# Two passes over the inputs of a state-space recurrence, and its token rows moved inside SBUF

## What was changed

- The input stage runs in two passes. Pass one does all that needs silu for all 8 chunks and leaves the input of softplus in `dt` and x in `y`. Pass two does softplus, four chunks of exp and then four of ln, the product, the turning, and the moving. B is turned from the reduced rows, no longer computed by 8 small matmuls.
- Token rows go from SBUF to SBUF: 256 DMAs, each from 16 partitions (1088 bytes of each) to one partition; the recurrence stage finds them in place and loads only its constants and C.
- In the recurrence stage GpSimd makes the diagonals of B and C.
- The output stage has three input buffers, doubled `summed` and `gated`, and adds a chunk after the next one is gated.

```diff
-                    sp.wait_ge(sem("tok_copied"), TILES * c)
-                    rows = tok_rows[(c - 1) * CH:c * CH, :].rearrange("(j p) f -> p j f", p=P)
-                    sp.dma_start(rows, tok_sb[(c - 1) % 2][:, :, :]).then_inc(tok_stored[(c - 1) % 2], 16)
-            for stored in (kept_x, kept_z, c_stored, tok_stored):
-                for i in range(2):
...
+                sp.dma_start(chunk(kept[0], c), chunk(y, c)).then_inc(kept_x[c % 2], 16)
...
+            for c in range(NCH):
+                sp.wait_ge(sem("tok_copied"), 3 * c + 3)
+                for j in range(TILES):
+                    b, v = NB2 * c + j // 2, WINDOWS * (j % 2)
+                    for h in range(2):
+                        for p in range(4):
+                            r = 32 * p + 16 * h + b
+                            sp.dma_start(tok[r:r + 1, v:v + WINDOWS, :],
+                                         tok_sb[c % 2][4 * h + p:P:8, j, :]).then_inc(tok_moved[c % 2], 16)
...
+                sp.wait_ge(tok_moved[i], MOVES * NCH // 2)
...
+            def steps(c):
+                pe.wait_ge(sem("dtc_copied"), c + 1)
                 if c >= 1:
                     pe.wait_ge(sem("b_copied"), c)
                 for j in range(TILES):
-                    for k in range(HF):
-                        mm = pe.matmul(b_ps[:, j, :], x[:, k, j * P:(j + 1) * P], w_b[:, k, :], start=(k == 0), stop=(k == 1))
+                    mm = pe.transpose(b_ps[:, j, :], dtc[c % 2][R:R + NS, j * P:(j + 1) * P], consts["ident"][R:R + NS, R:R + NS])
...
-            def steps(c):
-                pe.wait_ge(sem("dtc_copied"), c + 1)
-                pe.wait_ge(sem("x_copied"), 2 * min(c + 2, NCH))
+                if c >= 1:
...
-                    pe.matmul(x_ps[k][:, :], w_dt[:, k, :], dtc[c % 2][0:R, :], start=True, stop=True).then_inc(sem("d_done"), 1)
+                    pe.matmul(d_ps[k][:, :, :, :].rearrange("p j k d -> p (j k d)"), w_dt[:, k, :], dtc[c % 2][0:R, :],
+                              start=True, stop=True).then_inc(sem("d_done"), 1)
...
                 pe.wait_ge(sem("dtx_ready"), c + 1)
-                for j in range(TILES):
...
+                if c == 0:
+                    pe.wait_ge(sem("stepped"), 2 * NCH)
+                for i in range(2):
+                    if c >= 1:
+                        pe.wait_ge(sem("tok_copied"), 3 * c - 1 + i)
+                    for j in range(2):
+                        for k in range(HF):
+                            a = c * CH + (2 * i + j) * P
+                            mm = pe.transpose(d_ps[i][:, j, k, :], y[:, k, a:a + P], consts["ident"][:, :])
                     mm.then_inc(sem("turned"), 1)
...
-                if c >= 1:
-                    turn(c - 1)
-            turn(NCH - 1)
+            for c in range(NCH):
+                turn(c)
...
+            def convolved(c):
                 for k in range(HF):
...
+                    act.activation(chunk(y, c)[:, k, :], conv[:, k, :, :].rearrange("p b t -> p (b t)"),
                                    ACT.Silu).then_inc(sem("x_ready"), 1)
...
-            def soften(c):
...
+                act.activation(b_tok[:, TILES * c:TILES * (c + 1), :], b_ps[:, :, :], ACT.Copy).then_inc(sem("b_copied"), 1)
...
+                    act.activation(chunk(dt, c)[:, k, :], d_ps[k][:, :, :, :].rearrange("p j k d -> p (j k d)"), ACT.Identity,
+                                   bias=cols[:, k, 0:1]).then_inc(sem("stepped"), 1)
+
+            def exponential(c):
+                q = c % FOUR
+                if c == 0:
+                    act.wait_ge(sem("stepped"), 2 * NCH)
+                if c >= FOUR:
+                    act.wait_ge(sem("summed"), 2 * (c - FOUR) + 2)
+                act.activation(slack[:, q, :, :], chunk(dt, c), ACT.Abs).then_inc(sem("absolute"), 1)
+                act.wait_ge(sem("absolute"), c + 1)
+                act.activation(slack[:, q, :, :], slack[:, q, :, :], ACT.Exp, scale=-1.0).then_inc(sem("exp_done"), 1)
 
             def log(c):
...
+                q = c % FOUR
+                act.wait_ge(sem("slacked"), c + 1)
+                act.activation(plus_one[:, q, :, :], plus_one[:, q, :, :], ACT.Ln).then_inc(sem("ln_done"), 1)
...
             def by_token(c):
...
+                if c >= 2:
+                    act.wait_ge(tok_moved[c % 2], MOVES * (c // 2))
+                act.activation(tok_sb[c % 2][:, :, D:WIDE], b_tok[:, TILES * c:TILES * (c + 1), :], ACT.Copy).then_inc(sem("tok_copied"), 1)
+                for i in range(2):
+                    act.wait_ge(sem("turned"), 2 * c + i + 1)
+                    act.activation(tok_sb[c % 2][:, 2 * i:2 * i + 2, 0:D], d_ps[i][:, :, :, :].rearrange("p j k d -> p j (k d)"),
                                    ACT.Copy).then_inc(sem("tok_copied"), 1)
...
-                log(c)
+                convolved(c)
                 if c + 1 < NCH:
                     gates(c + 1)
-            by_token(NCH - 1)
+                steps(c)
+            for c in range(FOUR):
+                exponential(c)
+            for c in range(FOUR):
+                log(c)
+            for c in range(FOUR):
+                exponential(FOUR + c)
+                by_token(c)
+            for c in range(FOUR, NCH):
+                log(c)
+            for c in range(FOUR, NCH):
+                by_token(c)
...
+            def loosen(c):
+
+                q = c % FOUR
+                dve.wait_ge(sem("exp_done"), c + 1)
+                if c >= FOUR:
+                    dve.wait_ge(sem("summed"), 2 * (c - FOUR) + 2)
+                dve.tensor_scalar(plus_one[:, q, :, :], slack[:, q, :, :], 1.0, None, ALU.add).then_inc(sem("one_done"), 1)
+                dve.wait_ge(sem("one_done"), c + 1)
+                dve.scalar_tensor_tensor(out=slack[:, q, :, :], in0=plus_one[:, q, :, :], scalar=-1.0, in1=slack[:, q, :, :],
+                                         op0=ALU.add, op1=ALU.subtract).then_inc(sem("slacked"), 1)
+
...
+                dve.tensor_tensor(slack[:, q, :, :], plus_one[:, q, :, :], slack[:, q, :, :], ALU.subtract).then_inc(sem("summed"), 1)
+                dve.wait_ge(sem("summed"), 2 * c + 1)
+                dve.scalar_tensor_tensor(out=chunk(dt, c), in0=chunk(dt, c), scalar=0.0, in1=slack[:, q, :, :],
+                                         op0=ALU.max, op1=ALU.add).then_inc(sem("summed"), 1)
+                dve.wait_ge(sem("summed"), 2 * c + 2)
+                dve.tensor_tensor(chunk(y, c), chunk(dt, c), chunk(y, c), ALU.mult).then_inc(sem("dtx_ready"), 1)
+
             for c in range(NCH):
-                if c + 1 < NCH:
-                    convolve(c + 1)
+                convolve(c)
+            for c in range(FOUR):
+                loosen(c)
+            for i in range(2):
+                dve.wait_ge(kept_x[i], 8 * NCH)
+            for c in range(FOUR):
+                softplus(c)
+            for c in range(FOUR, NCH):
+                loosen(c)
...
-        NLOAD = 16 * (3 + GR + 8)
...
+            sp.dma_start(diag_b[:, :, :, :], w["diag_b"]).then_inc(sem("b_loaded"), 16)
...
-                for h in range(2):
-                    r = 32 * p + 16 * h
-                    sp.dma_start(tok[r:r + 16, :, :], by_time[p, h]).then_inc(sem("w_loaded"), 16)
-            sp.wait_ge(sem("w_loaded"), NLOAD)
+                sp.dma_start(c_in[:, g, :], c_rows[g].rearrange("n b t -> (n b) t")).then_inc(sem("c_loaded"), 16)
+            sp.wait_ge(sem("a_loaded"), 16)
+            sp.wait_ge(sem("b_loaded"), 16)
+            sp.wait_ge(sem("c_loaded"), 16 * (1 + GR))
...
-            pe.wait_ge(sem("w_loaded"), NLOAD)
-
...
-            act.wait_ge(sem("w_loaded"), NLOAD)
+            act.wait_ge(sem("a_loaded"), 16)
             act.activation(a_exp[:, :, :], a_log[:, :, :], ACT.Exp).then_inc(sem("a_done"), 1)
-            act.wait_ge(sem("a_ready"), 1)
+            act.wait_ge(sem("a_ready"), 2)
...
+        @block.gpsimd
+        def _(pool):
+            def b_diagonal(v):
+                if v >= 2:
+                    pool.wait_ge(sem("fed"), 4 * (v - 1))
+                of = tok[:, v, D:WIDE].unsqueeze(1).unsqueeze(3).to_broadcast([P, 2 * GR, NS, B8])
+                pool.tensor_tensor(b_blk[v % 2][:, :, :, :], diag_b[:, :, :, :], of, ALU.mult).then_inc(sem("b_ready"), 1)
+
+            pool.wait_ge(sem("b_loaded"), 16)
+            b_diagonal(0)
+            pool.wait_ge(sem("c_loaded"), 16 * (1 + GR))
+            c_of = c_in[:, :, :].rearrange("p g t -> p (g t)").unsqueeze(2).to_broadcast([P, GR * SEQ, B8])
+            pool.tensor_tensor(c_blk[:, :, :], c_of, diag_c[:, :].unsqueeze(1).to_broadcast([P, GR * SEQ, B8]),
+                               ALU.mult).then_inc(sem("c_ready"), 1)
+            for v in range(1, NWIN):
+                b_diagonal(v)
+
...
-            b_diagonal(0)
+            dve.memset(states[:, W - 1, :, :], 0.0).then_inc(sem("a_ready"), 1)
+            dve.memset(y_ps[:, :, :], 0.0).then_inc(sem("y_set"), 1)
```

(123 more changed lines are left out.)

127 lines of the change are left out of this document (20 added, 107 removed).

## The program it belongs to

```python
xz = x @ W_in
x_in, z = jnp.split(xz, 2, axis=-1)
x_conv = b_conv
x_conv = sum((x_pad[:, k:k + L, :] * W_conv[k] for k in range(D_CONV))) + b_conv
x_in = _silu(x_conv)
dbc = x_in @ W_xproj
dt = jax.nn.softplus(dbc[..., :DT_RANK] @ W_dt + b_dt)
Bm = dbc[..., DT_RANK:DT_RANK + D_STATE]
Cm = dbc[..., DT_RANK + D_STATE:]
A = -jnp.exp(A_log)

def step(state, inp):
    x_t, dt_t, B_t, C_t = inp
    dA = jnp.exp(jnp.clip(dt_t[:, :, None] * A[None], -10.0, 10.0))
    dB = dt_t[:, :, None] * B_t[:, None, :]
    state = jnp.clip(state * dA + x_t[:, :, None] * dB, -10.0, 10.0)
    y_t = jnp.einsum('bdn,bn->bd', state, C_t) + D * x_t
    return (state, y_t)
...
y = y * _silu(z)
return y @ W_out
```

## Baseline

| | before |
|---|---|
| median of 3 runs (lowest to highest), us | 4687.65 (4686.12 to 4689.23) |
| profiled execution, us | 4690.02 |
| its span in the trace, us | 4688.2 |
| busy share of TensorE, VectorE, ScalarE, GpSimd | 76%, 49%, 38%, 18% |

### Profiler output for the unedited kernel

How to read it: one execution, slowest core, us unless ns; L and a number is a source line. 1 busy time by engine, 2 the same in 40 slices (tenths; PEclk the granted TensorE clock), 3 DMA queues, 4 the chain that set the end, 5 groups by cost and what they waited for, 6 DMA issues and landing times. The chain is left out here.

```text
span 4688.2 us, 88654 instructions
## 1 busy us (share of the span) xinstructions
PE 3575.5 (76%) x32908; PEld 1966.5 (42%) x32908; DVE 2280.8 (49%) x5182; ACT 1788.9 (38%) x3457; POOL 859.1 (18%) x868
## 2 busy tenths in 40 slices
PE   4997368749993899589999659962988846994398
PEld 2554245425551344245555324331555514552243
DVE  3665452234445233256556323262999935563333
ACT  2444012113331344334334425564777622442043
POOL 1120017411100344222222013200000002110032
PEclk7999579968895899789999869975999968996599
DMA  2220033212210100122222010024000022220100
GB/s 76 59 57 21 6 134 69 28 47 63 53 32 16 30 0 0 25 43 44 43 43 43 1 34 0 0 78 81 1 1 1 1 73 74 55 50 4 35 0 18
DMA packets 203475, 169.24 MB, mean 36 GB/s; under 512 B 93570, under 2 KB 178180, under 8 KB 198564
## 3 DMA queue, kind: packets, MB, share of 16 engines
q1 hardware_dynamic: 191860, 155.27, 13.5%
q0 software_dynamic: 11264, 8.92, 1.4%
HBM read 106.93 MB, written 52.46 MB: 34 GB/s over the span
## 5 line engine op out<-in xcount | busy, mean ns | idle before, releaser
L601 ACT ACTIVATE att_prob<-att_slot 128x768 f32<-128x768 f32 (+1 forms) x384 | 283.9, 740 | 469.5 <-PE att_slot L494 316.6
L707 DVE TENSOR_REDUCE att_neg<-att_slot 128x6 f32<-128x768 f32 (+1 forms) x384 | 329.8, 862 | 244.0 <-PE att_slot L469 147.4
L2465 PE MATMUL e_out_ps<-e_hid,e_down_w 128*128 128x512 f32 x784 | 396.4, 595 | 2.0 <-POOL e_hid L2508 2.0
L1179 DVE TENSOR_REDUCE att_neg<-att_slot 128x6 f32<-128x768 f32 x256 | 244.7, 957 | 227.7 <-PE att_slot L975 224.1
L1100 ACT ACTIVATE att_prob<-att_slot 128x768 f32<-128x768 f32 x256 | 207.6, 811 | 330.9 <-PE att_slot L989 330.8
L2489 ACT ACTIVATE e_weight<-e_wb_ps 128x512 f32<-128x512 f32 x256 | 152.9, 597 | 397.5 <-PE e_wb_ps L2450 377.1
L2453 PE MATMUL e_g_ps<-main_hT,e_gate_w 128*128 (+1 forms) x528 | 272.8, 600 | 0.0
L2508 POOL TENSOR_TENSOR e_hid<-e_act,e_weight 128x512 f32<-128x512 f32 x128 | 163.4, 1277 | 490.7 <-PE e_out_ps L2465 194.5
L2553 DVE TENSOR_TENSOR e_hid<-e_act,e_weight 128x512 f32<-128x512 f32 x128 | 88.6, 692 | 320.6 <-PE e_out_ps L2465 202.1
L2465 PEld LDWEIGHTS e_out_ps<-e_hid,e_down_w 128*128 128x128 f32 x784 | 145.9, 189 | 198.1 <-issue 160.3
L2508 POOL TENSOR_TENSOR e_hid<-e_mid,e_weight 128x512 f32<-128x512 f32 x128 | 162.1, 1266 | 267.3 <-PE e_out_ps L2465 136.8
(11 more groups left out here) (445 smaller groups left out, 7517.6 us busy)
## 6 DMA issues: line engine op xcount, KB each, us to landing
stack_rows<-att_parts SPq DMA_DIRECT2D x192, 96.0 KB, 2.3
att_qst<-stack_rows SPq DMA_DIRECT2D x96, 96.0 KB
att_kst<-stack_rows SPq DMA_DIRECT2D x96, 96.0 KB
att_qst<-stack_rows SPq DMA_DIRECT2D x96, 64.0 KB
att_kst<-stack_rows SPq DMA_DIRECT2D x96, 64.0 KB
e_gate_w<-in_m_gate_w SPq DMA_DIRECT2D x6, 1024.0 KB, 5.0
e_down_w<-in_m_down_w SPq DMA_DIRECT2D x6, 1024.0 KB, 10.3
diff_q<-att_parts SPq DMA_DIRECT2D x64, 96.0 KB, 2.1
```

The costliest lines, as they stand in the source:

```text
L601: act.activation(prob[(k // 2) % 2][:, 2 * (k % 2):2 * (k % 2) + 2, :], x[:, :, 0:SW], ACT.Exp, scale=SCALE).then_inc(sem("exped"), 1)
L707: dve.tensor_reduce(neg[:, 2 * k:2 * k + 2, :], x, AX.X, ALU.max, negate=True).then_inc(sem("maxed"), 1)
L1179: dve.tensor_reduce(neg[:, :, k, :], x, AX.X, ALU.max, negate=True).then_inc(sem("maxed"), 1)
L2465: pe.matmul(out_ps[:, :], down_w[:, i, :], hid[i % RING][:, :], start=(i == 0 and not bias), stop=(i == NB - 1)).then_inc(sem("down_done"), 1)
```

## Timing with the edit

The kernel now needs 0.53% more time.

The changed kernel took 4712.93 us (median of 4 runs, 4707.25 to 4721.74) beside 4688.44 us (4 runs, 4686.12 to 4689.40) of the kernel before: the ratio is 1.0053, with a 95% interval of 1.0038 to 1.0068. It is slower by 24.5 us. The profiled execution took 4707.25 us; its span in the trace is 4705.4 us.

The account below looks back on a forecast made before the run. Stages stand in line, so their lengths add; SyncE's issues pace the inputs, VectorE is busy for most of the recurrence. Recurrence 19, outputs 22 and head 6 us sum to 47 off 4687.65: 4641 us, range 4612 to 4672 us.

Parts of the forecast that it names:

- the price of an issue: Input stage, pass two: SyncE issues each token-row move in about 0.37 us with the gap, so 256 take 94 us.
- the end of the input stage: Input stage: SyncE's issues set the pace, so inputs end about 200 us after they began, 35 later than before.
- the diagonals: Recurrence: 31 diagonals of 0.69 us leave the bounding engine; at a pitch of some 0.6, about 19 us go.
- strongest way to slower: Input stage: 256 single-partition transfers run slower than their 0.37 us issue; at 0.6 us, moves take 154 us, kernel 4700 us.
- The rest of the input stage: Input stage: pass one at 9 to 10 us a chunk ends some 85 us in; first token rows about 20 us later.
- The stretch of reading back: Between inputs and recurrence: 48 us of reading back shrink to about 7 of entry and constants, 41 off.
- The output stage: Outputs: gating the next chunk covers waits and loads no longer wait for weights; 71 becomes about 49 us, 22 off.
- The eight waits of 3.9 us: Outputs: the 3.9 us wait for TensorE in each of eight chunks is covered by gating the next chunk.

## Review

### Why the prediction was wrong: the price of an issue

The prediction was 4641 us, 47 less than before; measured were 4712.93 us, 24.5 more than the 4688.44 us of the kernel before (ratio 1.0053, interval 1.0038 to 1.0068). It saw that the issuing of the moves would set the end of the input stage. Two terms of its sum failed, the price of an issue and the diagonals, and the first alone turned the sign. The prediction also named a strongest way to slower, with a time near the measured one: transfers that run slower than their issue, 0.6 us each, 4700 us. The number came close, the mechanism did not: every move landed 2.2 us after its issue, with no growing delay, and it was the issue itself that took 0.59 us.

**The main cause of the measured outcome** is the time that SyncE takes to issue 256 small DMAs one after another: 162.22 us in the trace, 0.634 us each, with TensorE, VectorE and ScalarE busy for 14 to 30 us of them and the DMA engines for 0.11 of the time. With only the token rows sent back through DRAM (8 stores and 8 loads) the kernel took 4615.14 us against 4682.98 us of the kernel before on that chip, a ratio of 0.9852 (0.9836 to 0.9869): the moves cost about 92 us beside the way they replace (24.5 lost and 67.8 gained). With half of the moves issued by ScalarE in parallel the kernel took 4647.70 us, ratio 0.9926 (0.9910 to 0.9943). This sets the issuing engine and its queue apart from the transfer: the same 256 transfers to the same partitions, with the same median of 2.2 us from issue to landing, went out in 106 us.

**The term that was mis-sized** is the price of an issue. The prediction took 0.37 us, from six loads issued in 2.20 us and from a single store of 16 rows at 0.31 us, so 94 us for all. The moves took 0.634 us each, 162 us. Moves written to 16 partitions in place of one, moves read from 16 partitions side by side in place of every eighth, and transfers written to DRAM all had a median issue of 589 ns, with some 44 ns to the next: the price was neither that of the shape nor of the target. The trace of the kernel before had a row at the right price, stores from SBUF issued four at a time:

```profile
L352 SPq DMA_DIRECT2D stack_rows<-att_parts x192: 574/613/1950, 81.4 to 4184.4; - x192
```

The median there is 613 ns, and the first of a group of four, at 265.73 us, took 0.58 us. Being one of many in a row is not what made the moves dear: the first of the 256, after 24 us without an issue, took 0.57 us, while the six loads in a row had a median of 0.31 us. The prediction took the price of two other DMAs for that of the moves; the prices of these rows of the same trace, 0.31 to 0.61 us, would have given 79 to 156 us for 256 of them, and so a forecast of no clear sign. Dearer issues stand in it too: the eight loads of the token rows, 544 KB each, had a median of 0.94 us. Why some issues take 0.31 us and these 0.59 us stays open.

**The rest of the input stage came nearly as forecast.** The stage grew by 96.1 us in place of 35: 68 more for the moves, less 4 since the first move was issued 101 us after the stage began (105 were forecast), less 3 since the old stage was 169.2 us long and not the 166 that the prediction took. Pass one has a pace of 8.6 us a chunk against the 9 to 10 estimated. The stretch of reading back went from 57.7 to 16.6 us, 41.1 off, as said. With the rows through DRAM the whole stage took 136.7 us against 169.2 before, so two passes, with B turned from the reduced rows, are worth 32.5 us.

**The diagonals: the work moved, and the time stayed.** The prediction let 19 us go with the 31 diagonals that VectorE no longer makes, since GpSimd has room; the 256 steps shortened by 3.2 us. GpSimd had the room, but its instruction of 1.08 us fell on VectorE's clamps, and the pair of clamps beside it took 1.07 us in place of 0.49. Thirty clamps were so held, each until 0.15 us after GpSimd's instruction had ended; together they were 17 us longer than at their median of 292 ns, which is nearly all of the 19 us. The step with a diagonal took 2.32 us, against 2.34 before with the diagonal in line, and 1.73 without one. With the 31 diagonals put back on VectorE the steps took 463.9 us against 462.5, the kernel 1.0064 times the time before (1.0048 to 1.0081), and no clamp was longer than 294 ns. The Trainium skill, page "SBUF — State Buffer", section "Who interferes with whom", says that GpSimd and a VectorE `tensor_scalar` in a 2-port mode share a port pair that is locked for a whole instruction, and that a VectorE instruction with only one input in SBUF, outside such a mode, does not contend. The trace agrees as far as it goes: only the clamps, from SBUF to SBUF, are held (up to 1080 ns), while 59 adds, each with one input in PSUM, ran beside a diagonal and took 422 ns at most. No multiply ran beside one, and no trace names the ports. That rule, applied to the clamp before the run, would have left of the 19 us what happens not to overlap; the prediction asked only whether GpSimd had time.

**The output stage gave more than forecast,** 28.4 us in place of 22: a chunk takes 3.36 us, nearly all of it VectorE's own work, where 7.3 were needed before. The eight waits of 3.9 us that the prediction wanted covered are 31 us; it took 22 of them and does not show why.

On issuing from two engines: the Trainium skill, page "DMA: Bandwidth & Descriptors", section "Issuing engines are not separate DMA queues", says that issuing from several engines only saves the sequencer's issue time, "which is usually small relative to the DMA itself". Here it was not small: 0.59 us of issue for each 17 KB with the DMA engines at 0.11 of their time, and the second issuing engine took 54.5 us off the input stage (265.3 to 210.8 us).

### What to carry to other kernels

Before replacing a few large DMAs with many small ones, multiply their number by the price of an issue, taken at the dear end of what the trace shows: here the medians ran from 0.31 us to 0.61 us and more, and neither the bytes of a DMA nor whether it was issued alone told which. Afterwards look at the DMA engines' busy share: these moves left them at 0.11 and were bound by their issue. Work moved to GpSimd was not free here although GpSimd had time, because VectorE, the engine that bounds the steps, had a clamp held each time; look for single instructions of the bounding engine that have grown, not at busy sums. Here the other parts of the change (above all two passes and overlapped outputs) made the kernel 68 us faster with the token rows left in DRAM, and the moves took all of it back.

### What the runs showed of the hardware that was not expected

- An issue of a 16-row DMA in a long row of them had a median of 589 ns on SyncE whether it went to one partition, to 16, or to DRAM; a lone 16-row store took 0.31 us in the same kernel, and in the kernel before a lone store of 512 rows 0.38 us. The first move, after 24 us without an issue, took 0.57 us. ScalarE issued at 0.654 us each, beside SyncE and without slowing it.
- Landing was 2.2 us when the 16 rows went to one partition and 1.8 us when they went to 16 partitions or to DRAM.
- GpSimd made the diagonal of 128 x 512 in 1.08 us, where the page of the kernel before has 1277 and 1266 ns for other GpSimd multiplies of that size (lines L2508); VectorE needed 0.69 us.
- Each of the 30 clamps that GpSimd's diagonals held ended 0.15 us after the diagonal did.
- VectorE's multiply had its median at 420 ns in the trace of the changed kernel and at 405 ns in that with the diagonals back on VectorE, and yet a step was 1.73 us in both: it is the distance between starts that counts.
